# Three orders of work in a transformer layer on eight cores: an early variance, an earlier division, and one rounded copy moved to the scalar engine

**Profile.** How to read it: one execution, slowest core, us unless ns; L and a number is a source line. 1 busy time by engine, 2 the same in 40 slices (tenths; PEclk the granted TensorE clock), 3 DMA queues, 4 the chain that set the end, 5 groups by cost and what they waited for, 6 DMA issues and landing times.

```text
span 294.4 us, 5345 instructions; the slowest of 8 cores (292.6 to 294.4 us)
## 1 busy us (share of the span) xinstructions
PE 286.2 (97%) x1745; PEld 231.8 (79%) x1745; DVE 168.1 (57%) x265; ACT 146.8 (50%) x280; POOL 156.7 (53%) x128
## 2 busy tenths in 40 slices
PE   7989999999999999998999999999999999999995
PEld 6867888777877877777777888888888888888884
DVE  3747621676584647767599844574855644332234
ACT  2676379341476456657869527514235443333230
POOL 2634963891035005977840695998979995000000
PEclk9999999999999999999999999999999999999999
DMA  5998100004004000170398003040555300000003
GB/s 143 321 294 258 42 0 3 0 2 145 0 3 144 2 0 2 22 196 37 103 238 231 1 0 92 19 120 24 120 169 143 145 0 0 2 0 1 0 0 145
DMA packets 16299, 23.31 MB, mean 79 GB/s; under 512 B 1416, under 2 KB 8720, under 8 KB 16272
## 3 DMA queue, kind: packets, MB, share of 16 engines
q1 hardware_dynamic: 16256, 22.96, 27.0%
q10 hardware_dynamic: 16, 0.00, 0.0%
HBM read 20.86 MB, written 2.10 MB: 78 GB/s over the span
## 4 chain that ended last, share of the span: by engine, by line
PE 79%; ACT 6%; DMA 4%; issue 4%; DVE 3%; POOL 2%; SPq 1%; DVEq 0%; ACTq 0%; POOLq 0%
PE ps_unit L1163 12%; PE ps_unit L1165 11%; PE ps_unit L1164 11%; PE ps_o L1163 5%; PE ps_o L1165 5%; PE ps_o L1164 5%; PE ps_pair L1163 4%; PE ps_pair L1165 4%; PE ps_pair L1164 4%; ACT zT_full L609 3%; DMA rows<-x 3%; PE ps_pT L1163 2%; PE ps_pT L1165 2%; PE ps_pT L1164 2%; DMA left_raw<-W 2%
## 5 line engine op out<-in xcount | busy, mean ns | idle before, releaser
L471 POOL TENSOR_TENSOR w_lo<-w_raw,w_hi 128x512 fp32r<-128x512 f32 x24 | 33.2, 1406 | 17.4 <-ACT w_hi L596 17.4
L490 POOL TENSOR_TENSOR left_raw<-left_raw,left_raw 128x512 f32<-128x512 f32 x24 | 35.2, 1473 | 13.3 <-DVE T_lo L988 9.6
L967 DVE TENSOR_TENSOR h_lo<-h,h_hi 128x512 fp32r<-128x512 f32 x24 | 23.7, 986 | 21.7 <-ACT h_hi L687 21.4
L513 POOL TENSOR_TENSOR left_part<-left_raw,left_part 128x512 fp32r<-128x512 f32 x20 | 27.8, 1416 | 7.6 <-ACT left_part L698 7.6
L687 ACT ACTIVATE h_hi<-h 128x512 fp32r<-128x512 f32 x22 | 13.9, 633 | 29.2 <-PE ps_o L1165 28.1
L465 POOL TENSOR_TENSOR rstd<-var_eps,neg_half 128x1 f32<-128x1 f32 x16 | 9.7, 610 | 35.2 <-DVE var_eps L886 35.2
L1163 PE MATMUL ps_o<-w_lo,h_hi 128*128 128x512 f32 x64 | 24.9, 389 | 0.0
L1165 PE MATMUL ps_o<-w_hi,h_lo 128*128 128x512 f32 x64 | 24.9, 389 | 0.0
L1164 PE MATMUL ps_o<-w_hi,h_hi 128*128 128x512 f32 x64 | 24.9, 389 | 0.0
L676 ACT ACTIVATE h<-h,cols_sb 128x512 f32<-128x512 f32 x16 | 11.5, 716 | 23.6 <-DVE h L1003 23.6
L698 ACT ACTIVATE left_part<-left_raw 128x512 fp32r<-128x512 f32 x20 | 11.6, 621 | 16.1 <-POOL left_raw L490 16.1
(11 more groups left out here) (186 smaller groups left out, 821.0 us busy)
## 6 DMA issues: line engine op xcount, KB each, us to landing
left_raw<-W SPq DMA_DIRECT2D x28, 256.0 KB, 4.8
w_raw<-W SPq DMA_DIRECT2D x16, 256.0 KB, 6.6
rows<-x SPq DMA_DIRECT2D x8, 256.0 KB, 7.7
w_raw<-W SPq DMA_DIRECT2D x2, 1024.0 KB, 6.1
out<-rows SPq DMA_DIRECT2D x8, 256.0 KB, 2.1
wv_raw<-Wv SPq DMA_DIRECT2D x4, 256.0 KB, 6.3
wq_raw<-Wq SPq DMA_DIRECT2D x4, 256.0 KB, 7.9
wk_raw<-Wk SPq DMA_DIRECT2D x4, 256.0 KB, 8.0
```

Of the source, the lines that this page charges most:

```text
L471: pool.tensor_tensor(lo, raw, hi.bitcast(FP32), ALU.subtract).then_inc(w_ready_pool, 1)
L490: pool.tensor_tensor(out[:, :, :], a[:, :, :], b[:, :, :], sign).then_inc(left_sums, 1)
L513: pool.tensor_tensor(lo[:, :, :], raw[:, :, :], hi[:, :, :].bitcast(FP32), ALU.subtract)\
L967: dve.tensor_tensor(h_lo[:, q % 2, :], h_rows(q), h_hi[:, q % 2, :].bitcast(FP32), ALU.subtract)\
```

**Timings so far.**

| | us |
|---|---|
| median of 3 runs | 296.14 (295.82 to 296.17) |
| profiled execution, time of its slowest core | 295.9 |
| span of its slowest core, first to last instruction | 294.4 |
| spans of all cores | 292.6 to 294.4 |
| TensorE busy on the slowest core | 286.2, 97% |
| VectorE, ScalarE, GpSimd busy | 168.1 (57%), 146.8 (50%), 156.7 (53%) |

**Reference program.**

```
nx  = layernorm(x) * g1 + b1n
q, k, v = nx @ Wq + bq, nx @ Wk + bk, nx @ Wv + bv
s   = where(adj, q k^T / 8, -1e9);  attn = softmax(s)
x   = x + (attn v) @ Wo + bo
nx  = layernorm(x) * g2 + b2n
out = x + gelu(nx @ W1 + b1) @ W2 + b2        (hidden size 2048)
```

**Patch.** It has four edits. VectorE's list at the start: `mean_and_variance(2)` moves ahead of `cut_lo(V_CHUNK + KC - 1)`, and `normalise(2)` ahead of `row_stats(3)`. In the second attention `divide(n + 1)` moves ahead of `normalise(SUBS + n - 1)`. The rounding copy of h row 1 moves from VectorE to ScalarE, between `gelu(1)` and `full_zT(SUBS + SL + 2)`, with the counts of the semaphore `late_h_hi_ready` moved on by one.

```diff
             def hi_h(r):
-                i, k = (r - 2) // FC, (r - 2) % FC
-                if k == FC - 1:
-                    act.wait_ge(acc_done, SL * (i + 1))
-                else:
-                    act.wait_ge(mlp_done, (FC - 1) * i + k + 1)
+                if r >= 2:
+                    i, k = (r - 2) // FC, (r - 2) % FC
+                    if k == FC - 1:
+                        act.wait_ge(acc_done, SL * (i + 1))
+                    else:
+                        act.wait_ge(mlp_done, (FC - 1) * i + k + 1)
                 act.wait_ge(h_ready, r + 1)
                 act.activation(h_hi[:, r % 2, :], h_rows(r), ACT.Copy).then_inc(late_h_hi_ready, 1)
...
             gelu(1)
+            hi_h(1)
             full_zT(SUBS + SL + 2)
...
-                if q < 2:
+                if q < 1:
                     dve.tensor_copy(h_hi[:, q % 2, :], h_rows(q)).then_inc(h_hi_ready, 1)
                     dve.wait_ge(h_hi_ready, q + 1)
                 else:
-                    dve.wait_ge(late_h_hi_ready, q - 1)
+                    dve.wait_ge(late_h_hi_ready, q)
...
             row_stats(2)
+            mean_and_variance(2)
             cut_lo(V_CHUNK + KC - 1)
-            mean_and_variance(2)
+            normalise(2)
             row_stats(3)
-            normalise(2)
             mean_and_variance(3)
...
                 lo_o(n)
+                divide(n + 1)
                 if n > SL:
                     normalise(SUBS + n - 1)
-                divide(n + 1)
                 residual(n)
```

**Outcome.** New time over old: 0.9977, so close to no change.

The changed kernel takes **295.12 us** (median of 22 runs, 294.32 to 296.27), the kernel before 295.75 us beside it on the same chips: a ratio of 0.9977, 95% interval 0.9967 to 0.9987. The profiled execution took 295.34 us. Forecast were 295.5 us on a profiled execution of 295.9.

The account below looks back on a forecast made before the run. TensorE, busy 286.2 of 294.4 us, bounds the kernel. Core 1 loses 0.6 and 0.97 us, to 292.8; core 7 stays at 294.0 and, plus 1.5, gives 295.5 us. Range 294.3 to 296.0 us.

Parts of the forecast that it names:

- gain of 0.6 us on core 1: Start, transposes of z(2): variance and z(2) done earlier shorten TensorE's wait by 0.6 us on core 1, 0 on core 7.
- z(2) starts 2.7 us after the start of its statistics: Sign in the profile after, on cores like 1: this distance at the start would be about 2.7 us, where it was 3.3.
- the extra round with its turns: Second attention, one round before the last: multiply and z(12) take turns with GpSimd's lo parts; z(12) ends at 125.9, cost 0.
- The hole: TensorE's idle time of some 0.5 us before h row 1, expected to move before row 2; gain taken as 0.
- core 7 stays at 294.0 and becomes the slowest: Sum: core 1 falls to 292.8 us, late-started core 7 gains nothing; 294.0 + 1.5 = 295.5 us.
- the division's wait: TensorE idle before the last transposes of probabilities, second attention: 0.97 us to gain on core 1, on cores 0 to 5.
- rival A: Whole kernel, the forecast itself: a core with a late start sets the time, 295.5 us; chance 0.47.
- B: Whole kernel: no core is late by much, cores like 1 are slowest, 294.3 us, up to 294.9; chance 0.31.
- the bound of what can be told from no change: Whole kernel time: about 0.2% (0.6 us) can be told from no change, which puts the bound at 295.55 us.
- the forecast's two sides: The main case's 0.47 lay across the 295.55 us bound: 0.19 to faster, 0.28 to no change.
- C: Rows of h: late start as in rival A, but z(15) beats GpSimd, `down(2)` 0.3 us earlier; 295.2 us, chance 0.11.
- DMA landings: Start of the kernel: core 7's lateness, 2.25 us idle before its first product of v, comes from these and needn't recur.

Follow-up runs that it names:

- Edit 1: Variance and z of sub-tile 2 moved earlier in VectorE's list at the start; alone against the kernel before: 295.69 us beside 295.82, ratio 0.9998.
- Edit 2: Division moved ahead of z in VectorE's list in the second attention; alone against the kernel before: 294.9 us, ratio 0.9974.
- Edit 3: Rounding copy (hi part) of h row 1 moved from VectorE to ScalarE; alone against the kernel before: 295.91 us, ratio 0.9999.

**Why the prediction was right, and where not.**

**Edit 1: right on its cores, over-counted.** The size (0.6 us), the order of events and the 0.23 us that stay are as forecast. The step "gain of 0.6 us on core 1" was carried on as the gain of cores "like core 1", but the wait was on two of eight only, and on 3 of 24 over the three traces without the edit. And "z(2) starts 2.7 us after the start of its statistics" missed: it was 3.05 on core 0, as GpSimd's run, which sets the port, doesn't move with the statistics. The distance to the end of `cut_lo` was the one that held.

**Edit 2: right.** 0.97 us forecast, 1.0 measured, on the cores named; the extra round with its turns came out within 0.2 us (z(12) was to end at 125.9, and ended at 126.10, with GpSimd's run starting 0.31 us later than in the earlier trace rows). The tail of a core with the edit is that of a core that never had the wait.

**Edit 3: right at 0, a little below.** The hole moved to row 2 as forecast, 0.14 us of issue order decided it, and the price is 0.07 us. I had bounded it at 0 from below (0 to 0.1 gain). Up to row 2 that is exact, 6.51 us in both traces; the loss comes in front of row 4 or row 2, behind the rows that I had counted, and why it does so is not shown.

**The sum: inside its range, but its leading step failed.** That step is "core 7 stays at 294.0 and becomes the slowest". It took two things from one execution for those of a late core in general.

The first is the end at 294.0 us. Over 22 executions the slowest core has a median of 293.55 and was over 1.2 us above its median core in only 6.

The second is that a late core gains nothing. Core 7 lacked the division's wait, but the lack doesn't go with lateness. In the three traces without edit 2 (before, edit 1 alone, edit 3 alone) 5 of 24 cores lack it, and the other four are the shortest or second shortest of their execution (291.8 to 292.8 us). The slowest core of edit 3's trace, core 6 with 294.4 us and a late start (first product of v at 11.14 us), has it:

```profile
137.44 0.63 PE L1261 MATMUL ps_pT<-ident,probs 128*128 128x128 f32 x4 [0.83 <-DVE probs L942]
```

So late cores gain by edit 2 like the others, as a rule. The runs agree: between 86 runs of the kernel before and 41 with edit 2 (alone, with edit 1, and the change) the ordinary core gains 0.9 us and the slowest 0.8, and the slowest stands 0.84 us above the median core in the one and 0.92 in the other (means; the difference of 0.08 has a 95% interval of -0.12 to 0.27). What holds of rival A is that some core is late in most executions, before the change and after it; that it holds the gain down to 0.4 us does not.

The spans lie between rivals A (294.0) and B (292.8), nearer A. From the profiled 295.9 I expected 0.4 us off; measured are 0.6 between medians. That is 295.12 us, below the 295.55 that I had set as the bound of what can be told from no change, and the ratio's interval lies below 1: of the forecast's two sides it came out on "faster" (0.61). That 295.5 lies within 0.4 us of the result is in part luck: the step that held the gain down failed, and the range was wide enough for rivals A, B and C alike.

**What made a start late** I had put down to "DMA landings" alone. Landings start it (of Wv or of the first half of x, either); half the speed afterwards adds to it. Four recorded drops had an idle stretch of 1.6 to 2.9 us ahead of the first product of v, and two more, in the version with Wv ahead, stretches of 2.78 and 3.56 us ahead of the warm-up. But stretches of 1.63, 2.05 and 2.54 us also passed without a recorded drop, so what decides between them stays open. That fewer warm-up products make late cores more frequent is likely but not shown: it is 7 of 12 runs against 18 of 86 over all versions with edit 1, seven products and x in its usual place. The version with x and Wv exchanged was slower because of the order on VectorE, so it doesn't show what an early Wv alone would do; an arrangement in which both land early wasn't tried.

**What to carry over.**

Read a wait on every core before pricing its removal: 0.9 us that two cores of eight have is worth nothing to a median, and the gain of the slowest core is that of its own waits. A lateness seen in one execution is a sample; take the slowest and the ordinary core over several runs before using it as a bound, and don't take whatever else that core has or lacks as a part of its lateness. When a hole moves instead of closing, follow the queue of the engine that is late to the next consumer, and move that too: the later division of W2 was worth minus 0.3 us alone and plus 0.3 with the rows behind it reordered.

**What was unexpected of the hardware.**

- GpSimd's 128x1 power, 0.55 us alone, takes 0.98 to 1.00 us when VectorE's subtraction runs: even this small instruction waits for the port and then needs 0.40 us.
- Between back-to-back GpSimd instructions the waiting VectorE gets exactly one turn each: 1.52 and 1.51 us for two of its instructions inside one run of three (4.42 us).
- On four cores TensorE's granted clock was still 1.00 in the idle stretch and for 0.8 to 1.6 us of the work behind it (worked out from the mean clocks of 1 us windows), and only then fell to 0.50 for some 3 us, while the engine was busy. On two cores of the version with Wv ahead it fell within the idle stretch (0.75 and 0.77 between 8 and 9 us, work from 8.72 and 9.52 us on). On one core products took 1.91 us for four at a recorded 1.00.
- Warm-up products took 1.73 us on some cores and 3.19 us on others of one execution (14 records), with a granted clock of 1.00 recorded on both.
